# Order of the elements in the evictions of transposed convolution tiles: channels inside, batches outside

**Profiler page.** How to read it: one execution, slowest core, us unless ns; L and a number is a source line. 1 busy time by engine, 2 the same in 40 slices (tenths; PEclk the granted TensorE clock), 3 DMA queues, 4 the chain that set the end, 5 groups by cost and what they waited for, 6 DMA issues and landing times. The chain is left out here.

```text
span 1856.2 us, 34035 instructions
## 1 busy us (share of the span) xinstructions
PE 1770.9 (95%) x14079; PEld 1026.9 (55%) x14143; DVE 1430.6 (77%) x2104; ACT 1281.5 (69%) x2090; POOL 691.9 (37%) x501
## 2 busy tenths in 40 slices
PE   8669999999999999999999999999999999679998
PEld 7635555555555555555555555555555555256665
DVE  6976777777777777777777777777777777389997
ACT  5766777777777777777777777777777777432222
POOL 0205333544353335343533354435443333233332
PEclk8989999999999999999999999999999999789999
DMA  6100010001000100010001000000000000412221
GB/s 247 35 35 12 24 35 2 13 23 35 1 13 24 36 1 13 24 35 1 13 24 35 1 13 24 35 1 15 21 1 1 1 1 1 148 35 80 80 80 46
DMA packets 24039, 58.70 MB, mean 32 GB/s; under 512 B 7256, under 2 KB 7768, under 8 KB 22608
## 3 DMA queue, kind: packets, MB, share of 16 engines
q1 hardware_dynamic: 23888, 56.55, 9.2%
HBM read 47.61 MB, written 8.93 MB: 30 GB/s over the span
## 5 line engine op out<-in xcount | busy, mean ns | idle before, releaser
L840 ACT ACTIVATE banks<-banks,ratios 128x512 f32<-128x512 f32 x768 | 476.1, 658 | 137.6 <-PE banks L612 137.3
L536 PE MATMUL banks<-hT,w_q 128*128 128x512 f16 x2048 | 529.0, 381 | 11.8 <-PEq L59 6.1
L612 PE MATMUL banks<-o_hl,w_o 128*128 128x512 f16 x2048 | 532.0, 382 | 6.4 <-DVE o_hl L731 4.5
L835 ACT ACTIVATE banks<-banks,ratios 128x512 f32<-128x512 f32 x768 | 492.9, 665 | 31.6 <-PE banks L536 20.9
L789 POOL TENSOR_TENSOR q_f<-q_f,q_sin 128x1024 f32<-128x1024 f32 x128 | 301.0, 2352 | 294.5 <-DVE q_sin L688 294.5
L688 DVE TENSOR_TENSOR q_sin<-banks,rope_q 64x1024 f32<-64x1024 f32 x256 | 312.8, 1222 | 13.4 <-POOL q_f L789 8.2
L612 PEld LDWEIGHTS banks<-o_hl,w_o 128*128 128x128 f16 x2048 | 187.5, 98 | 243.6 <-DVE accT L741 17.1
L536 PEld LDWEIGHTS banks<-hT,w_q 128*128 128x128 f16 x2048 | 191.7, 98 | 235.1 <-issue 8.0
L845 ACT ACTIVATE o_hl<-banks 128x512 f16<-128x512 f32 x256 | 139.0, 595 | 145.1 <-PE banks L596 145.1
L741 DVE SCALAR_TENSOR_TENSOR accT<-banks,scales,accT 128x512 f32<-128x512 f32 x224 | 157.9, 747 | 60.8 <-PE banks L612 55.0
L563 PEld LDWEIGHTS banks<-w_kv,hT 128*128 128x128 f16 x3072 | 183.4, 98 | 30.4 <-issue 0.6
(11 more groups left out here) (116 smaller groups left out, 1743.2 us busy)
## 6 DMA issues: line engine op xcount, KB each, us to landing
codes<-in_codes SPq DMA_DIRECT2D x40, 512.0 KB, 3.7
accT<-in_xT SPq DMA_DIRECT2D x8, 1024.0 KB, 12.0
x_f<-in_x SPq DMA_DIRECT2D x32, 256.0 KB, 2.9
out<-res SPq DMA_DIRECT2D x32, 256.0 KB, 2.1
kv_s<-in_kv_scales SPq DMA_DIRECT2D x8, 512.0 KB, 4.9
hT<-aggb_rows SPq DMA_DIRECT2D x1, 2048.0 KB, 14.4
hT<-in_base_T SPq DMA_DIRECT2D x1, 1024.0 KB, 6.4
aggw_rows<-agg_sb SPq DMA_DIRECT2D x1, 512.0 KB, 2.7
```

The costliest lines, as they stand in the source:

```text
L536: mm = pe.matmul(banks[:, tile], w_q[:, n[2], kt * RF * HD + tile * HD:kt * RF * HD + (tile + 1) * HD], hT[:, kt, hp, t0:t0 + CHUNK], star ...
L612: mm = pe.matmul(o_bank(t), w_o[:, p[2], h * D + tile * P:h * D + (tile + 1) * P], o_hl[:, op, h], start=h == 0 and op == 0, stop=op == 1, ...
L835: act.activation(banks[:, tile], banks[:, tile], ACT.Copy, scale=ratio(0, n, tile, kt)).then_inc(q_scaled[tile], 1)
L840: act.activation(o_bank(t), o_bank(t), ACT.Copy, scale=ratio(1, p, 2 * pair + t, h)).then_inc(o_scaled, 1)
```

**Starting point.**

- time, median of 3 runs: 1854.08 us (1853.8 to 1854.81)
- the profiled execution's own time: 1857.97 us
- its span in the profile: 1856.2 us
- TensorE (PE) busy: 1770.9 us, 95% of the span
- VectorE (DVE) busy: 1430.6 us, 77%
- ScalarE (ACT) busy: 1281.5 us, 69%
- GpSimd (POOL) busy: 691.9 us, 37%

**Reference program.**

```python
def reference(x, cond_128, fside_S_0, ...):
    # x: (128, 32, 512) float32; batch, 32 channels (the sequence S of attention), 512
    x = x + attn(cond(x, cond_128, weight, c_weight, fside_S_0), q, k, v, o codes and scales)
    x = x + ffn(cond2(x, cond_128, ...), base_W, gate_W, lora_A, lora_B)
    return x

def cond(x, c, weight, c_weight, bias):
    out = lax.conv_general_dilated(x, weight, window_strides=(1,), padding=[(4, 4)],
                                   dimension_numbers=('NCH', 'OIH', 'NCH'), feature_group_count=4)
    return out + einsum('nd,od->no', c, c_weight)[:, :, None] + bias[None, :, None]

def attn(hidden_states, ...):
    q = hidden_states @ dequant(q_codes, q_scales)      # k and v alike, then rope, softmax, o
```

**Modification.** The view of hT that both evictions write, and that the subtraction also reads, is walked with the four channels as the innermost dimension and the 128 batches outside; before, it was the batches inside and the channels outside. The view of the PSUM bank is turned in the same way, so each element comes from the same place and goes to the same place as before. The bank itself is filled as before.

```diff
     def in_hT(part, t):
 
         k, g = unit(t // 2)
         s0 = g * CG + t % 2 * 4
-        return hT[:, k, part].rearrange("p (b s) -> p s b", s=S)[:, s0:s0 + 4]
+        return hT[:, k, part].rearrange("p (b s) -> p b s", s=S)[:, :, s0:s0 + 4]
 
     def turned(t):
-        return bank[3 + t % 3].rearrange("p (s b) -> p s b", s=4)
+        return bank[3 + t % 3].rearrange("p (s b) -> p b s", s=4)
```

**Forecast.** The prediction took VectorE to bound the convolution stage, with TensorE the limit after the change. From 1854 us it took off about 27 us of TensorE idle time, giving 1827, and added 1 for the clock: 1828 us, range 1819 to 1848.

**After the run.** Change in run time: -1.8%.

The kernel took 1820.99 us, median of 4 runs (1820.03 to 1822.56), against 1853.94 us before; the ratio is 0.9822, 95% interval 0.9805 to 0.9839, so 33 us or 1.8% faster.

What follows compares the result with a forecast made beforehand.

Steps and rivals of the forecast that it cites:

- the evictions are slow because of the 64-byte step: Convolution stage, both hT evictions: stores 64 bytes apart take 2532 and 2518 ns, against 595 and 686 in runs of 32.
- the PSUM steps are affordable: Evictions' PSUM reads in 512-byte steps: even at 1.2 us a store, VectorE needs only about 2.05 us a tile.
- VectorE is the limit of the first stage: Convolution stage, first 121 us: VectorE's 32 subtractions and 32 context additions set the pace, 2.9 us a tile.
- VectorE had almost no idle time: Convolution stage: VectorE carries its subtractions and additions almost without idling, busy 20.00 of 20 us between 80 and 100 us.
- each run of four might cost what one element cost: hT evictions: a store in runs of four takes about a quarter of its old time, 0.65 to 0.8 us.
- what is saved is TensorE's idle time, 27 us: Convolution stage: saves 23.3 us of idle before the transposes plus some 3.5 of the 6.1 us before attention.
- attention and the last stage are untouched: Everything after the convolution stage: the change acts only in the first 121 us, so no time changes there.
- 1 us added for a lower clock: Whole kernel: an allowance of 1 us, from 1827 to 1828 us, for a clock that may be granted lower.

**Why the prediction was right, and 7 us short.**

The prediction said 1828 us, between 1819 and 1848; the kernel took 1820.99 us. The main cause of the 33 us: the float16 evictions jumped 64 bytes in hT at every element, which made them 2.4 to 2.5 us instead of 0.60 (ScalarE) and 0.68 us (VectorE). Before, VectorE's 32 subtractions set the pace of the first stage, at about 2.9 us a tile. With the four channels inside, TensorE sets it, at about 1.9 us, and attention starts at 89.2 us instead of 121.3 in the profiled pair.

- That the evictions are slow because of the 64-byte step, and that the PSUM steps are affordable: right, and shown for ScalarE, whose copy only stores into hT. With the stores in runs of four and PSUM read straight through, the evictions took 598 and 681 ns; with PSUM read in 512-byte steps 597 and 681. With the stores left at lone elements 256 bytes apart they took 2448 and 2594 ns. VectorE's subtraction also reads hT in the order in which it stores, and no run parts the two, so for VectorE the order in hT is shown as the cause, and the store alone is not.
- That VectorE is the limit of the first stage: right, and half of the story. With VectorE's subtraction alone put back to the old order the kernel took 1854.16 us, no different from before; the quicker copy on ScalarE by itself was worth nothing. With ScalarE's copy alone put back it took 1834.22 us: VectorE's order brings 20.5 us, and ScalarE's the other 13 us once VectorE is out of the way (9.1 of them in the stage, 3.9 in the opening of attention), since ScalarE's old pace of about 2.3 us a tile lies above TensorE's 1.9. That VectorE had almost no idle time holds only from 36 us on: in the first 36 us its additions waited 10.9 us for TensorE.
- That each run of four might cost what one element cost, so 0.65 to 0.8 us for an eviction: this step fell, without consequence, for the forecast did not need it. The copy took 597 ns and the subtraction 681, the price of a plain copy, so that the rule came close by luck: with runs of only two elements they took 617 and 681, where it gives 1.3 us. No such price for each run showed; in these runs the price came only where every element jumped.
- That what is saved is TensorE's idle time, 27 us: right in kind, and a little too large. In the profiled pair TensorE's idle time in the stage fell by 24.1 us (36.6 to 12.5): its transposes still waited 4.7 us for VectorE of the 23.3 that were all counted as saved, while the gap ahead of attention shrank by 4.4 us (6.1 to 1.7) and not by 3.5.
- That attention and the last stage are untouched, with 1 us added for a lower clock: here lie nearly all of the 7 us that were missing, for the clock moved the other way. The profiled execution of the kernel before ran 4 us above its median, with TensorE at 1.2 GHz from 24 to 34 us. The profile of the kernel with VectorE's subtraction alone put back, an execution of 1853.77 us, has no such stretch. Against it the changed kernel gains 32.5 us: 25.6 of TensorE's idle time in the stage, 2.3 of its busy time there (79.0 to 76.7 us, the mean granted clock 0.93 and 0.96), and 4.6 in the opening of attention, up to its first matmul with w_o (45.6 to 41.0 us). Across all the kernels that opening took 40.8 and 41.0 us where its first 10 us ran at a clock of 1.00, and 43.7 to 45.7 us where they ran at 0.50 to 0.66. The 4.6 us do not come for certain: with runs of two, where TensorE was idle as briefly before attention (1.7 us), those 10 us ran at 0.51 and the kernel took 1825.98 us. When the clock falls there, the runs here do not explain.

The Trainium skill, page "SBUF — State Buffer", section "Door 1: The DMA port swizzle", says that SBUF has 16-byte lines and that at least two consecutive accesses to one line are needed to keep the full rate. The traces agree: with two in a row on one line the evictions took 617 and 681 ns, with none in a row 2428 to 2594 ns. The page "Vector Engine (DVE) Microarchitecture Reference", section "Measured stream behaviour on trn2", asks for runs of two or more adjacent 4-byte words, measured there on 4-byte elements. Here VectorE ran as fast with pairs of 2-byte elements (681 ns), and even with near neighbours out of order (680 ns), as with runs of four (681 ns), and the measurement decides for float16.

**What to carry to other kernels.**

When an eviction takes several times what another of its shape takes in the same profile, look at how far apart its consecutive elements in SBUF lie, and turn the walk so that at least two in a row stay close together; the strided side can be given to the PSUM read. Work out the new pace as the slowest of all engines of the loop, since here each eviction cured alone gave 0 or 20.5 us and both 33. Of the 33 us about 7 came not from TensorE's gaps but from its clock, most of them in the opening of the next stage, whose instructions the change did not touch. So look at the granted clock on both sides of the change and behind it, and take an execution near the median for it: the profiled one of the kernel before had a stretch at 1.2 GHz that a kernel of the same time did not have.

**What the runs showed of the hardware that was not expected.**

Reading a float32 PSUM bank in 512-byte steps costs ScalarE and VectorE nothing against reading it straight through (597 and 681 ns against 598 and 681). A float16 store that jumps at every element costs (2428 - 597) / 512 = 3.6 ns more for each on ScalarE, at 64 bytes, and as much at 256 bytes (2448 ns); with every second element jumping it costs almost nothing (617 ns). Why one near neighbour hides a jump that otherwise makes the eviction four times as long (2428 against 597 ns) is left open.
